# Two float32r pieces in place of three bf16 in an edge gather and scatter, with more rows fetched by matmuls

## The edit

Pieces of messages and of the table are two float32r words instead of three bf16; the one-hots are float32r too. Tiles 2, 3, 6 and 7 of a group are fetched by matmuls instead of 3 and 7. ScalarE spreads four fifths of each tile and VectorE one, instead of one and four. The score slots in SBUF are laid out in two tensors, so that float32r tensors can lie under one. Renamed buffers and moved offsets are left out below.

```diff
-FETCHED = (G // 2 - 1, G - 1)
+FETCHED = (2, 3, 6, 7)
+MATCHED_AT = (0, 1, 3, 4)
+FETCHED_AT = (1, 2, 4, 5)
+TAKEN_AT = (3, 4, 6, 7)
-PIECES = 3
-VHI = HI - 1
+PIECES = 2
+BY_VECTOR = (0,)
+BY_SCALAR = (1, 2, 3, 4)
...
 def load_targets(eng, g, u):
-            eng.dma_start(target_rows[u]..., target_dram[bass.ds(g, 1), :]...)
+            for f in range(NF):
+                eng.dma_start(target_rows[u][f]..., target_dram[bass.ds(g, 1), f * 5 * EP:(f + 1) * 5 * EP]...)
...
 def edge_group(g, last):                      # ScalarE
                 act.wait_ge(sem("messages"), g + 1)
-                nc.scalar.activation(pieces[:, 0, :], msg, ACT.Copy).then_inc(sem("piece1"), 1)
-                act.wait_ge(sem("left1"), g + 1)
-                nc.scalar.activation(pieces[:, 1, :], left, ACT.Copy).then_inc(sem("piece2"), 1)
-                act.wait_ge(sem("piece3"), g + 1)
+                nc.scalar.activation(pieces[:, 0, :].bitcast(f32r), msg, ACT.Copy).then_inc(sem("high_piece"), 1)
+                act.wait_ge(sem("low_piece"), g + 1)
                 for s in range(G):
                     if s == 2 and not last:
                         copy_fT(g + 1)
                     if not isinstance(g, int) or g:
                         act.wait_ge(sem("tile_summed"), G * (g - 1) + s + 1)
-                    nc.scalar.activation(last_fifth[:, s], pieces[:, :, s * F:(s + 1) * F], ACT.Copy, scale=hi_is[:, VHI, s:s + 1])...
+                    for h in BY_SCALAR:
+                        nc.scalar.activation(spread_pieces[:, s, :, h, :], pieces[:, :, s * F:(s + 1) * F], ACT.Copy, scale=hi_is[:, h, s:s + 1])...
...
 def compute(g, u, k, first, counts, last, end):   # VectorE
-                    dve.wait_ge(sem("last_fifth_spread"), G * g)
+                    dve.wait_ge(sem("spread_by_scalar"), len(BY_SCALAR) * G * g)
...
-                nc.vector.tensor_tensor(left, msg, pieces[:, 0, :], ALU.subtract).then_inc(sem("left1"), 1)
+                nc.vector.tensor_tensor(pieces[:, 1, :].bitcast(f32r), msg, pieces[:, 0, :], ALU.subtract).then_inc(sem("low_piece"), 1)
                 for s in range(2, 4):
                     match_low(g, s, first)
-                dve.wait_ge(sem("left1"), g + 1)
-                dve.wait_ge(sem("piece2"), g + 1)
-                nc.vector.tensor_tensor(pieces[:, 2, :], left, pieces[:, 1, :], ALU.subtract).then_inc(sem("piece3"), 1)
-                dve.wait_ge(sem("piece3"), g + 1)
+                dve.wait_ge(sem("low_piece"), g + 1)
                 for s in range(G):
                     if s >= 4:
                         match_low(g, s, first)
+                    taken_here = [f for f in range(NF) if TAKEN_AT[f] == s and not end]
                     for h in range(HI):
-                        if h < VHI:
-                            nc.vector.tensor_scalar(spread[:, s, :, h, :], ...)
-                        if s in (4, 7) and not end:
-                            take_fifth(g + 1, s // 5, h, 1 - u)
+                        if h in BY_VECTOR:
+                            nc.vector.tensor_scalar(spread_pieces[:, s, :, h, :], ...)
+                        for f in taken_here:
+                            take_fifth(g + 1, f, h, 1 - u)
...
                     match(g + 1, s, 1 - u)
-                    if s in (0, 2):
-                        match_target(g + 1, s // 2, 1 - u, k + u)
-                    if s == 2:
-                        stage_his(g + 1)
+                    for f in range(NF):
+                        if MATCHED_AT[f] == s:
+                            match_target(g + 1, f, 1 - u, k + u)
...
 def fetch_rows(g, f):                         # TensorE
                 for c in range(5):
                     for i in range(PIECES):
-                        ins = nc.tensor.matmul(rows_out, target_oh[:, 5 * f + c, :], table[c][:, i]..., ...)
+                        ins = nc.tensor.matmul(rows_out, target_oh[:, f % 2, c * EP:(c + 1) * EP], table[:, c, i]..., ...)
...
 def edge_group(g, u, k, first, last):         # TensorE
-                    if s in (1, 3):
-                        fetch_rows(g + 1, s // 2)
+                    for f in range(NF):
+                        if FETCHED_AT[f] == s:
+                            fetch_rows(g + 1, f)
```

More of the change, by code:

```diff
@@ L64 @@
 LOW = LO + 7
-PIECES = 3
-VHI = HI - 1
+PIECES = 2
+BY_VECTOR = (0,)
+BY_SCALAR = (1, 2, 3, 4)
+EARLY_SLOTS = 11
 BEHIND = 4
@@ L79, in build @@
     f32 = mybir.dt.float32
+    f32r = mybir.dt.float32r
     f16 = mybir.dt.float16
@@ L108, in sem, with below @@
             return sems[name]
-        T = sb("scores", SLOTS * HEADS * D)
+        with ExitStack() as overlaid:
+            def below(name, cols, dt=f32r):
+                return overlaid.enter_context(nc.sbuf_tensor(name, [128, cols], dt))
+            TOt = below("target_onehots", 2 * 5 * EP)
+            TBt = below("row_table", 5 * PIECES * HI * F)
+            EOt = below("source_onehots", G * LOW)
+            ESt = below("spread_pieces", G * PIECES * HI * F)
+        assert 2 * 5 * EP + 5 * PIECES * HI * F + G * (LOW + PIECES * HI * F) <= (SLOTS - EARLY_SLOTS) * HEADS * D
+        T2 = sb("late_scores", (SLOTS - EARLY_SLOTS) * HEADS * D)
+        T = sb("scores", EARLY_SLOTS * HEADS * D)
         XH = sb("nodes_and_gaps", QN * D + ON * F)
@@ L144, in build @@
         XA = hTt[:, 0:HC]
-        XJ = T[:, 1200:1200 + HC]
-        XJn = grid(T, NT + 1, 3000, F, P)
+        XJ = T[:, 1160:1160 + HC]
+        XJn = grid(T, NT + 1, 2790, F, P)
         cfill = CL[:, 0:FILL]
-        at = [5000]
+        at = [2790 + (NT + 1) * F + 6]
         def take(n):
@@ L164, in build @@
         f8 = [taken(G * R), taken(G * R)]
-        fT = taken(EP)
-        Wblk = taken(G * F)
+        Wblk = qTt[:, HC + EJ:HC + EJ + G * F]
         low = hTt[:, HC:HC + (2 * ROUND - 1) * EP]
-        low_pairs = taken((2 * ROUND - 1) * EP // 2)
+        low_pairs = CL[:, FILL:FILL + (2 * ROUND - 1) * EP // 2]
         lowh = PS[:, 5, :].bitcast(bf16)[:, 0:(2 * ROUND - 1) * EP]
[L170 to L173, removed]
+        ranked = CL[:, 2000 + G * EP:2000 + G * EP + ROUND * EP].bitcast(bf16).rearrange("p (s c) -> p s c", s=2)
+        fT = CL[:, 2000 + G * EP + ROUND * EP:2000 + G * EP + ROUND * EP + EP]
+        target_oh = TOt[0:P, :].rearrange("p (f c e) -> p f (c e)", f=2, e=EP)
+        o = take(2 * 5 * EP // 2)
+        row_places = [(Rt, 0), (Rt, 320), (MBt, 0), (MBt, 320), (Vt, HC + 2 * NF * NG), (Vt, HC + 2 * NF * NG + 320), (T, o), (T, o + 320)]
+        target_rows = [[t[0:P, a:a + 5 * EP // 2].bitcast(f16) for t, a in row_places[NF * u:NF * u + NF]] for u in range(2)]
+        target_cut = Ht[0:NG, G * F:G * F + NF * 5 * EP // 2].bitcast(f16).rearrange("p (f c e) -> p f c e", f=NF, c=5)
         target_hi = Vt[:, HC:HC + NF * NG]
         target_lo = Vt[:, HC + NF * NG:HC + 2 * NF * NG]
-        hi_matches = Vt[:, HC + 2 * NF * NG:HC + (2 + HI) * NF * NG]
-        key_rows = [taken(G * EP) for _ in range(2)]
+        key_rows = [CL[:, 2000:2000 + G * EP], X1t[:, 2 * G * F:2 * G * F + G * EP]]
         key_turned = grid(Rt, EJ // KB, 0, EP, KB)
@@ L182, in build @@
         WattT = T[0:R, o:o + F]
-        iota_i = taken(LOW).bitcast(i32)
+        iota_i = kTt[:, HC + EJ:HC + EJ + LOW].bitcast(i32)
         iota_h = taken16(LOW, f16)
[L185 to L190, removed]
+        msg = Ht[:, 0:G * F]
+        pieces = T[:, 0:PIECES * G * F].rearrange("p (i c) -> p i c", i=PIECES)
+        onehot = EOt[:, :].rearrange("p (s c) -> p s c", s=G)
+        spread_pieces = ESt[:, :].rearrange("p (s i h f) -> p s i h f", s=G, i=PIECES, h=HI)
         dst_o = take(EJ)
         dst_i = T[:, dst_o:dst_o + EJ].bitcast(i32)
-        hi_all, lo_all, key_all, trash_all = (taken(EJ) for _ in range(4))
-        at[0] = max(at[0], 11600)
+        hi_all, lo_all = (t[:, HC:HC + EJ] for t in (qTt, kTt))
+        key_all, trash_all = (taken(EJ) for _ in range(2))
         cnt_all = taken(EJ)
         cidx_all = taken(EJ).bitcast(i32)
-        assert at[0] <= SLOTS * HEADS * D, at[0]
+        src_i = cidx_all
+        assert at[0] <= EARLY_SLOTS * HEADS * D, at[0]
         srcf_all, dstf_all = cnt_all, trash_all
@@ L213, in build, with slot @@
         trash = col(ROUND)
-        hi_now = col(NF * HI)
+        hi_now = col(HI * NF).rearrange("p (k f) -> p k f", k=HI)
         lane_i = col(1).bitcast(i32)
         lane = col(1)
-        rest = XJ[0:P, 0:NT * F].rearrange("p (h c f) -> p c h f", h=HI, c=5)
         rows_f32 = XJn[:, 0:NT, :].rearrange("p (h c) f -> p c h f", c=5)
-        third = PIECES * HI * F // 2
-        table = [t[0:P, HC + third * j:HC + third * j + third].bitcast(bf16).rearrange("p (i h f) -> p i h f", i=PIECES, h=HI)
-                 for t, n in ((qTt, 3), (kTt, 2)) for j in range(n)]
+        table = TBt[0:P, :].rearrange("p (c i h f) -> p c i h f", c=5, i=PIECES, h=HI)
         rows_out = PS[:, 7, EP:EP + HI * F]
```

(69 more changed lines are left out.)

23 lines of the change are left out of this document (11 added, 12 removed).

## What the kernel has to compute

```python
xa = ssp(x)
g = jnp.einsum('pr,fr->pf', f_ij, W_att)
x_i = ssp(jnp.einsum('nf,gf->ng', xa, W_i) + b_i)
x_j = ssp(jnp.einsum('nf,gf->ng', xa, W_j) + b_j)
msg = x_j[idx_j] * g
m = x_i + jax.ops.segment_sum(msg, idx_i, num_segments=n_atoms)
...   # residual layers, layer norm, then two transformer_conv layers with softmax over edges, layer norm
```

## The kernel as it stood

| | before |
|---|---|
| median of three runs | 3560.32 us (3557.52 to 3562.93) |
| profiled execution, span | 3562.4 us |
| TensorE busy | 3187.2 us (89%) |
| VectorE busy | 2896.8 us (81%) |
| GpSimd busy | 2663.7 us (75%) |
| ScalarE busy | 999.1 us (28%) |
| from 1000 to 1600 us (edge groups): TensorE, VectorE, GpSimd, ScalarE busy | 569.3, 524.1, 489.0, 114.5 us |
| the same stretch: granted TensorE clock, DMA share | 0.99, 0.33 |
| from 2420 us to the end (attention): TensorE, VectorE, GpSimd busy | 972.5, 853.8, 814.4 us |

### One profiled run, no edit

One profiled execution on the slowest core, in us unless ns is written; L12 is line 12 of the kernel. 1 busy time (PEld: TensorE's weight loads), 2 busy tenths in 40 slices (PEclk: granted clock), 3 DMA queues, 4 the chain that ended last, 5 costly groups with the idle time before them and its releaser, 6 DMA issues.

```text
span 3562.4 us, 64347 instructions
## 1 busy us (share of the span) xinstructions
PE 3187.2 (89%) x20040; PEld 1823.5 (51%) x20040; DVE 2896.8 (81%) x8886; ACT 999.1 (28%) x1689; POOL 2663.7 (75%) x1764
## 2 busy tenths in 40 slices
PE   4899999999999999999999999976788888899996
PEld 3566666666666666666666666642222222322222
DVE  6688888888888888888888888868677775877886
ACT  3111111111111111111111111133455554233433
POOL 2288888888888888888888888861787888476874
PEclk7999999999999999999999999987899999999998
DMA  8633333333333333333333333315545452232320
GB/s 311 247 49 50 45 44 50 50 50 49 50 44 45 49 50 50 49 50 46 44 49 50 50 49 50 39 2 151 151 127 150 129 151 75 78 89 76 89 64 9
DMA packets 265753, 271.38 MB, mean 76 GB/s; under 512 B 145252, under 2 KB 224717, under 8 KB 265673
## 3 DMA queue, kind: packets, MB, share of 16 engines
q1 hardware_dynamic: 90905, 163.09, 15.3%
q0 software_dynamic: 131712, 19.76, 12.7%
q10 hardware_dynamic: 43056, 87.49, 8.0%
HBM read 189.11 MB, written 81.07 MB: 76 GB/s over the span
## 4 chain that ended last, share of the span: by engine, by line
POOL 47%; PE 19%; issue 17%; DVE 6%; DMA 5%; ACT 3%; SPq 3%; POOLq 1%; DVEq 0%
POOL edge_counts L486 27%; POOL nodes_and_gaps L477 14%; PE PS L1404 6%; PE PS L1427 6%; DMA edge_counts<-small 4%; POOL scores L541 4%; PE PS L1436 3%; SPq L366 2%; POOL counts_and_logs L524 1%; DVE scores L1142 1%; DVE PS L1153 1%; DVE counts_and_logs L1128 1%; PE PS L1416 1%; DMA edge_counts<-counts_and_logs 1%; ACT scores L729 1%
## 5 line engine op out<-in xcount | busy, mean ns | idle before, releaser
L1303 PE MATMUL PS<-scores 128*128 128x320 bf16 x11760 | 1707.2, 303 | 132.5 <-DVE scores L974 69.1
L1303 PEld LDWEIGHTS PS<-scores 128*128 128x128 bf16 x11760 | 1156.9, 99 | 664.4 <-DVE scores L974 160.5
L486 POOL DMA_INDIRECT edge_counts<-small x752 | 1211.6, 1611 | 282.0 <-issue 282.0
L541 POOL TENSOR_TENSOR scores<-scores,max_of_targets 125x896 f32<-125x896 f32 x335 | 701.5, 2140 | 191.4 <-ACT max_of_targets L724 142.0
L477 POOL DMA_INDIRECT nodes_and_gaps<-xj_rows,small x588 | 580.9, 988 | 242.4 <-issue 162.8
L974 DVE TENSOR_SCALAR scores<-scores,small 128x192 bf16<-128x192 bf16 x3136 | 748.2, 304 | 3.5
L889 DVE SCALAR_TENSOR_TENSOR scores<-scores,small,PS 128x512 bf16<-128x512 f32 x784 | 573.0, 731 | 0.0
L1142 DVE TENSOR_TENSOR scores<-PS,counts_and_logs 125x896 f32<-125x896 f32 x350 | 377.8, 1082 | 204.0 <-PE PS L1404 76.9
L624 ACT ACTIVATE scores<-nodes_and_gaps 128x512 bf16<-128x512 f32 x98 | 61.7, 630 | 1403.6 <-DVE nodes_and_gaps L952 929.8
L729 ACT ACTIVATE scores<-scores 125x896 f32<-125x896 f32 x350 | 329.9, 948 | 372.8 <-POOL scores L541 365.9
L1404 PE MATMUL PS<-q_features,k_features 64*125 64x448 f32 x1400 | 371.1, 612 | 68.0 <-DVE scores L1142 65.1
(11 more groups left out here) (192 smaller groups left out, 2124.0 us busy)
## 6 DMA issues: line engine op xcount, KB each, us to landing
counts_and_logs<-edge_counts SPq DMA_DIRECT2D x70, 980.0 KB
scores<-tile_keys ACTq DMA_DIRECT2D x96, 512.0 KB
edge_counts<-counts_and_logs SPq DMA_DIRECT2D x50, 766.0 KB
edge_counts<-counts_and_logs SPq DMA_DIRECT2D x35, 980.0 KB
running_max<-fetch_targets ACTq DMA_DIRECT2D x48, 312.5 KB
max_of_targets<-fetch_targets ACTq DMA_DIRECT2D x48, 312.5 KB
edge_counts<-small POOLq DMA_INDIRECT x752
nodes_and_gaps<-xj_rows,small POOLq DMA_INDIRECT x588
```

The source lines that it names most:

```text
L486: pool.indirect_dma_start(cnt_dram, bass.IndirectOffsetOnAxis(ap=index[:, s:s + 1], axis=0), value[:, s:s + 1], None, compute_op=ALU.add). ...
L541: nc.gpsimd.tensor_tensor(t, t, MB, ALU.subtract).then_inc(sem("shifted"), 1)
L1303: ins = nc.tensor.matmul(PS[:, b, 0:HI * F], onehot[:, s, b * P:b * P + 128], spread[:, s, i].rearrange("p h f -> p (h f)"), start=first a ...
```

## A guess before measuring

It took the fetch-and-take chain to bound each edge group: 20.6 us of VectorE work plus 2.1 us of waits, 22.7 against 23.1 us; 98 x 0.35 = 34 us less gave 3526 us, 8 in 10 between 3370 and 3720.

## Timing with the edit

New time over old: 1.0941, so slower.

The changed kernel takes 3896.7 us (3895.4 to 3898.4), the kernel before 3561.6 us on the same chip: a ratio of 1.0941 (95% interval 1.0926 to 1.0957), slower by 335 us. The profiled execution has a span of 3894.5 us.

The account below looks back on a forecast made before the run.

Parts of the forecast that it names:

- What sets the end is then no engine but the chain: Edge stage: one PSUM bank holds a fetch, so fetch and take alternate four times a group; period 22.7 us against 23.1.
- 2.1 us of such waits a group: Edge stage: VectorE's reckoned waits for fetches in each group, set beside 1.60 us already waited for the first fetch.
- the 0.14 us of full clock: TensorE in the edge stage: float32r matmuls assumed to keep the bf16 pitch, giving about 17 us of sums and fetches a group.
- 20.6 + 2.1 = 22.7: Edge-stage group period in us: VectorE's work of 20.6 plus 2.1 of waits for fetches, against 23.1 before.
- 4.6 for spreads: VectorE, each edge group: net us saved by losing 24 of 32 spreads.
- 0.6 for a subtraction: VectorE, each edge group: us saved by one subtraction less.
- 4.3 for takes: VectorE, each edge group: us added by twenty takes instead of ten, in dependent chains rather than hidden between spreads.
- 1.7 for one-hots: VectorE, each edge group: us added by 32-bit one-hots, about 0.49 us instead of 0.40, over eight tiles and four targets.
- the 632-column cast to float16: VectorE: an existing cast whose time, about 0.49 us, was used as the price of a 32-bit one-hot.
- The feared way to the slow side: TensorE's fetch chain: float32r matmuls paced at 0.19 us, group about 28 us, kernel about 4040 us; slower overall given 0.42.

## Looking back

### Why the prediction was wrong

The change made the kernel slower by 335 us, 3896.7 against 3561.6 us, where it was forecast at 3526 us with an upper bound of 3720.

- **The main cause: four fetched tiles in place of two make a ring of waits that is longer than GpSimd's work, and TensorE's clock makes it longer still.** With two tiles fetched, and float32r pieces and ScalarE's four fifths kept, the kernel took 3553.8 us, as before the change. The ring: TensorE sums six tiles and makes four fetches, which VectorE takes in dependent chains; from the start of the last fetch's takes VectorE and ScalarE need 8.1 us until TensorE has the next group's first tile, while TensorE has 3.0 us of sums left. In one group read from the trace it is 8.1 us of this, 5.3 us for the first two tiles and 13.3 us of further work of TensorE, 26.7 us, where GpSimd needed 23.1 us before the change. That all fetches share one PSUM bank costs TensorE 0.4 us a group.
- **"What sets the end is then no engine but the chain": right in kind.** GpSimd's idle time ahead of its scatters went from 63.7 us in 600 (its 0.3 us gaps) to 178.9 us, and TensorE and VectorE each wait for the other's side of the ring.
- **The step that failed is the price of the waits, "2.1 us of such waits a group".** Every matmul of the sum was priced at the 0.14 us of full clock, and the 2.1 us had no working. Measured were 4.4 us. TensorE stands idle 5.2 us ahead of a group's first tile, and the tile behind the idle time runs at a granted clock of 0.50, in 3.03 in place of 1.47 us. From there to the first fetch it is 5.3 us, where it is 3.1 us at full clock. With spare matmuls in that gap the clock stayed at 1.00, the waits were 2.1 us and the kernel took 3686.9 us: 210 of the 335 us are the clock. The Trainium skill, "TensorE: Matmul & The Clock Gate" (section "What's actually happening"), says the same in kind, that the default state is throttled and activity releases it, and reckons the ramp at under 1% of a typical kernel's span. Here it comes back in each of 98 groups and is 210 / 3897 = 5.4%; the measurement decides.
- **A second term was left out: 1.2 us a group in which VectorE is neither busy nor in its wait for fetches.** It is made of short gaps around its small dependent operations, 12.9 us in 600 ahead of the chained takes alone (600 - 474.1 - 99.3 = 26.6 us over 22.5 groups). The sum over the stretch closes: 21.0 busy + 4.4 wait + 1.2 = 26.6 us, where 20.6 + 2.1 = 22.7 was forecast.
- **VectorE's busy time was forecast at 20.6 us and measured at 474.1 / 22.5 = 21.0 us, partly by luck.** The forecast's own terms, 20.2 before, less 4.6 for spreads and 0.6 for a subtraction, plus 4.3 for takes and 1.7 for one-hots, add up to 21.0 and not 20.6; with 21.0 the same working gives no gain, about 3560 us. Two terms missed in opposite directions: the takes rose by about 3 us of busy time a group (2.7 to 5.7) where 4.3 was forecast, the one-hots by 2.8 us (3.9 to 6.7) where 1.7 was. A tile's one-hot in 32-bit words took 0.558 us in place of 0.405, more than the 0.49 us of the 632-column cast to float16 whose time the forecast took for it. The Trainium skill, "VectorE: DVE Perf Modes" (the perf-mode tier table), has `tensor_scalar` in SBUF at 4x for bf16 and 2x for fp32; the direction agrees, and the measured ratio is 1.4.
- **The takes were priced as if wholly on the chain.** With 16 of 20 left out, 5.1 us of work, a group lost 2.5 us, of which 0.7 us in the group read is again TensorE's time from a group's first tile to the first fetch. With spare matmuls as well the kernel took 3532.7 us, 364 us less than the changed kernel, where the two edits alone took off 210 and 241 us.
- **The feared way to the slow side, that the 32-bit weight load would pace float32r matmuls at 0.19 us, did not come:** at full clock a weight load grew from 99 to 188 ns, and yet ten matmuls follow each other in 1.47 us, 0.147 us each.
- **Giving ScalarE four of five spreads was a gain:** with VectorE spreading four again the kernel took 3981.3 us.

What stays open: whether another place of the fetches shortens the ring. With all four moved to the first four tiles the kernel took 3996.7 us; a second PSUM place for fetched rows was not tried, and by the 0.4 us a group that TensorE waits for the bank it would give back about 40 us in this order of work (an estimate, 98 x 0.4). Of the 125 us that remain with the clock full, no run shows how they divide between the takes, the 8.1 us of VectorE and ScalarE and the further fetches.

### What to carry to other kernels

When work is taken off the engine that sets the pace, price the next limit as a ring, not as a sum over one engine: list each handover in program order and see where the engine that loses work will stand idle. If that is TensorE, and it idles for some microseconds in each round ahead of work on the ring, price the first tile after it at half clock: here idle times of 5.2, 3.8 and 3.3 us were each followed by ten matmuls in 3.03 to 3.04 us in place of 1.47 us. The same idle time was free here while GpSimd set the pace (two tiles fetched, TensorE idle 5.1 us a group at a granted clock of 0.87, 3553.8 us) and cost 2.2 us a round once TensorE was in the ring.

### What the runs showed of the hardware that was not expected

- Fewer matmuls made TensorE slower: passes fell from 120 + 30 to 80 + 40 a group and the granted clock in the edge stage from 0.99 to 0.88. 48 more matmuls a group, of no use to the result, saved 210 us.
- At full clock float32r matmuls of 320 columns followed each other every 0.147 us, against 0.136 us for bf16 before the change (30 from 1228.94 to 1233.03 us), with a weight load nearly twice as long, 188 against 99 ns.
- ScalarE's spreads of 128 elements start about 0.29 us apart (8 in 2.44 us), VectorE's dependent takes of 64 elements about 0.32 us apart (4 in 1.24 us). At these sizes time does not follow size: ScalarE's cast of 512 elements took 0.630 us, one spread of 128 elements 0.391 us.
